# Token-norm squares first on ScalarE, and the variance products among the sums of mix layer 1: an audio-tower kernel on one core

## The chip, the cores and the metric

One core of a Trainium2 chip runs the whole program. The metric is the device time of one execution in microseconds (us); lower is better.

## The reference

The input is 64 x 4 x 256 (batch, channels, time). Three blocks follow one another, all with 64 features and 32-bit floats:

```python
# mix block: 8 steps of a neighbour recurrence in time, in both directions, each (time x 64) @ (64 x 64)
for _ in range(8):
    up   = relu(a + shift_r(up)   @ W2.T + b2)
    down = relu(a + shift_l(down) @ W2.T + b2)
h = relu(c + (shift_r(up) @ W4.T + b4) + (shift_l(down) @ W4.T + b4))
# attention block on layernorm(h): the "token norm" is this layernorm
q, k, v, gates = projections(layernorm(h))
out = sigmoid(o) * (M q) / max(|n q|, 1e-6)     # gated linear recurrence over time
h = h + out / sqrt(mean(out * out) + 1e-8) * norm_scale
# 8 experts on layernorm(h), weighted by a softmax over a batch mean
h = h + ffn(layernorm(h))
```

## The kernel before

The 64 batch rows are worked in G = 8 groups of 8. A "turn" of the program works on three groups at a time: turn `it` runs the mix block of group `it`, the token norm and attention of group `it - 1` (`att`), and the closing norms of group `it - 2` (`late`). Turns 2 to 7 have all three; turn 8 has no mix block, and `late` in it and in turn 9 is true without `mix`. After the turns come the experts.

Every engine has its own instruction stream, written out by hand with semaphores, so the order of `turn` in each engine's function is the order of its work. TensorE issues what is written under `@block.tensor`, ScalarE under `@block.scalar`, VectorE (DVE) under `@block.vector`.

*Mix layer.* The mix block's state stands in U, its sums in the four PSUM banks TB[0..3]. One layer is `layer`: bank sums 0 and 1 (`bank_sum`, L839, 32-bit), the input products 0 and 1 (`inputs`, L821, bf16), then the same for banks 2 and 3. The ReLU of banks 0 and 2 runs on ScalarE (L551), that of 1 and 3 on VectorE (L1309) in layers 0 to 4; layers 5 to 7 are all on ScalarE. The ReLU of a bank waits for the bank's input product, the next layer's sum of a bank for its ReLU.

*Quarters of the array.* Each product is 64 x 64 and takes a quarter of TensorE's array. It is issued for both halves of the rows (`r` = 0 and 1): with the output in the same half, the two take the quarters of one diagonal; with the halves exchanged they take the other diagonal. `SWAPPED[k, late]` names the banks whose sums exchange halves in layer k: banks 1 and 3, and in a late turn's layer 3 also bank 2. `turned` keeps account of which half a bank's state lies in. A product of 32-bit floats is recorded as two passes, so a `bank_sum` leaves four records and a bf16 input product two.

*Token norm.* `center` (L894) subtracts the mean: half h goes to QB[h]. ScalarE squares it into SQ (L626). `same_half` with `mean_mat` (L901) gives the variance in QB[2 + h], both halves on the same diagonal. ScalarE takes the logarithm (L639) and exponential (L643), VectorE multiplies (XC_IS, L1412), and TensorE projects (L874). ScalarE reads the first projection with L656 (gate f), then L660, a table load (L662), tanh (L665) and on; VectorE scans L660's result (L1422).

*Attention output's norm.* ScalarE squares HR into SQL (L619). In turns with mix, its mean (`rms`, also L901) is issued inside layer 3: `rms(0)`, bank sum 3, `rms(1)`, bank sum 2, then both input products. Later VectorE adds it up (L1428), ScalarE takes L679 and L683, GpSimd multiplies (L476), and VectorE updates HH (L1479), which TensorE centres again (L894).

ScalarE's order at the start of a turn is: ReLU of layer 0 (banks 0, 2); the two squares SQL (L619); the two squares SQ (L626); ReLU of layer 1; L639 x2; L643 x2; ReLU of layer 2; L656 x2; L660 x2; table load.

Of the kernel before, what the change touches and what calls it, by code (L numbers as in the profile page):

```python
# [46 lines left out]
def build(nc, x, tok_in, tok_W2, tok_W4, Wq, bq, Wk, bk, Wv, bv,  # L47
          Wg, bg, input_bias, norm_scale, Wr, br, W1, b1, g1, be1, m1, v1, W2, b2, g2, be2, m2, v2, Wo, bo, out):
    with ExitStack() as ctx:
        def sb(name, shape):  # L50
            return ctx.enter_context(nc.sbuf_tensor(name, shape, F32))
# [6 lines left out]
        mean_mat = sb("mean_mat", [P, P])  # L58
# [45 lines left out]
        SQ = sb("SQ", [P, PC])  # L104
# [69 lines left out]
        QB = [QBALL[:, 512 * j:512 * j + 512] for j in range(4)]  # L174
# [8 lines left out]
        def hs(h):  # L183
            return slice(HC * h, HC * h + HC)
# [4 lines left out]
        def rowsof(ap, c=T):  # L189
            return ap.rearrange("p (n c) -> p n c", c=c)  # L190
# [79 lines left out]
        def after(engine, semaphore, count):  # L270

            if not isinstance(count, int) or count > 0:
                engine.wait_ge(semaphore, count)
# [8 lines left out]
        ahead = {n: sem("ahead_" + n) for n in ("l1_mm", "h1", "l2_mm", "h2")}  # L282

        SWAPPED = {(k, late): (1, 3) for k in range(1, 8) for late in (False, True)}
        SWAPPED[3, True] = (1, 2, 3)
        turned = {(j, k, late): sum(j in SWAPPED[i, late] for i in range(1, k)) % 2
                  for j in range(4) for k in range(1, 9) for late in (False, True)}

# [246 lines left out]
        def _(act):  # L535
# [11 lines left out]
            def relu(it, k):  # L547

                for j in range(4) if k in ON_ACT else (0, 2):
                    act.wait_ge(s["mix_mm"], 32 * it + 4 * k + j + 1)  # L550
                    nc.scalar.activation(U3[:, 2 * j:2 * j + 2, 1:T + 1], rowsof(TB[j][:, :]), ACT.Relu)\  # L551
                        .then_inc(s["relu_a"], 1)
# [53 lines left out]
            def turn(it, mix, att, late, plain=False):  # L606
                a, l = it - 1, it - 2
# [5 lines left out]
                if mix:  # L613
                    after(act, s["fin_mm"], 2 * it)
                    relu(it, 0)
                if late:
                    for h in range(2):
                        act.wait_ge(s["hr_out"], 2 * l + h + 1)
                        nc.scalar.activation(SQL[:, hs(h)], HR[:, hs(h)], ACT.Square).then_inc(s["sqo_out"], 1)  # L619
                if att:  # L620
                    if not plain:
                        after(act, s["ik_out"], 2 * a)
                        after(act, s["u_out"], 2 * a)
                    for h in range(2):
                        act.wait_ge(s["lnc_mm"], 2 * a + h + 1)
                        nc.scalar.activation(SQ[:, hs(h)], QB[h][:, :], ACT.Square).then_inc(s["sq_out"], 1)  # L626
# [20 lines left out]
                    ahead_h2(0)  # L647
                if mix:
                    relu(it, 2)
                if att and plain:  # L650
                    att_plain(a, ga)
                if att and not plain:
# [89 lines left out]
                if mix:  # L742
                    act.wait_ge(s["fin_mm"], 2 * it + 1)
                    nc.scalar.activation(hh(gm, 0), TB[0][:, :], ACT.Relu).then_inc(s["h1_a"], 1)

            turn(0, True, False, False)
            act.wait_ge(derived, 3)
            turn(1, True, True, False)

            act.wait_ge(setup_out, 8)  # L750
# [6 lines left out]
            act.wait_ge(rows_rs, 1)  # L757
            nc.scalar.activation(v_rows, v_rows, ACT.Exp, scale=-0.5).then_inc(rows_rs, 1)
            turn(2, True, True, True)
            for it in range(3, G):  # L760
                turn(it, True, True, True)
# [31 lines left out]
            for i in range(N_PARKED + 1, len(made)):  # L793
                h1(i)
                F, p = made[i - 2] // EP, made[i - 2] % EP
# [6 lines left out]
        def _(pe):  # L802
# [13 lines left out]
            def inputs(k, j, buf, late):  # L816


                for r in range(2):
                    out_half = r ^ (j in SWAPPED[k, late] if k else j % 2)  # L820
                    mm = pe.matmul(TB[j][half[out_half], :], w_in[D * r:D * r + KA, 0, :],  # L821
                                   XB[D * r:D * r + KA, buf, 512 * j:512 * j + 512], start=(k == 0), stop=True)
                mm.then_inc(s["mix_mm"], 1)
# [10 lines left out]
            def bank_sum(it, k, j, late):  # L834

                relu_done(pe, it, k - 1, j)
                for r in range(2):
                    down = r ^ turned[j, k, late]
                    pe.matmul(TB[j][half[r ^ (j in SWAPPED[k, late])], :], w2T[half[r], D * r:D * r + D],  # L839
                              U3[half[r], 2 * j:2 * j + 2, 2 * down:2 * down + T], start=True, stop=False)  # L840

            def layer(it, k, buf, late, beside=None):

                for p in range(2):
                    if p == 1 and late and k == 3:
                        for h, j in enumerate((3, 2)):
                            beside(h)
                            bank_sum(it, k, j, late)
                    else:
                        for j in (2 * p, 2 * p + 1):  # L850
                            bank_sum(it, k, j, late)
                    for j in (2 * p, 2 * p + 1):
                        inputs(k, j, buf, late)
# [44 lines left out]
            def same_half(bank, mat, src, done):  # L898

                for r in range(2):  # L900
                    mm = pe.matmul(bank[half[r], :], mat[half[r], D * r:D * r + D], src[half[r], :],  # L901
                                   start=True, stop=True)
                mm.then_inc(done, 1)
# [62 lines left out]
            def experts_in(t, banks, done):  # L966
                F = t // EP
                for i in range(2):
                    for k in range(2):
                        r, e = k, k ^ i  # L970
                        mm = pe.matmul(banks[k][half[e], :], fw1[half[r], t % EP, D * e:D * e + D],  # L971
                                       XN2[half[r], HC * F:HC * F + HC], start=True, stop=True)
                        if i == 1:
                            mm.then_inc(done, 1)

            def experts_mid(t, hidden, banks, done):
                for k in range(2):
                    for e in range(2):
                        mm = pe.matmul(banks[k][half[e ^ k], :], fw2[half[e], t % EP, D * e:D * e + D],  # L979
                                       hidden[half[e], k, :], start=True, stop=True)  # L980
                    mm.then_inc(done, 1)

            def ahead_step(i, done=0):

                if i < N_AHEAD:
                    after(pe, ahead["h1"], 2 * (done + i))
                    experts_in(stored[i], TB[0:2], ahead["l1_mm"])
                if i > 0:
                    j = i - 1
                    pe.wait_ge(ahead["h1"], 2 * (done + j) + 2)  # L990
                    after(pe, ahead["h2"], 2 * (done + j))
                    experts_mid(stored[j], H1[j % 2], TB[2:4], ahead["l2_mm"])

            def turn(it, mix, att, late, plain=False):
                a, l = it - 1, it - 2
# [5 lines left out]
                buf = 0 if plain else it % 2  # L1001
# [14 lines left out]
                if last_late:  # L1016
                    pe.wait_ge(range_max, 1)
                    pe.wait_ge(s["den_sq"], 2 * G - 1)
                    pe.transpose(QB[0][0:1, 0:P], wide_f[:, 0:1], ident[:, :]).then_inc(range_mm, 1)
                    ahead_step(5)  # L1020
                if mix:
                    layer(it, 1, buf, late)
                if att:
                    for h in range(2):
                        pe.wait_ge(s["sq_out"], 2 * a + h + 1)
                        if not plain:
                            after(pe, s["hr_out"], 2 * a + h - 1)
                        same_half(QB[2 + h], mean_mat, SQ[:, hs(h)], s["var_mm"])
                if last:
                    pe.wait_ge(s["den_sq"], 2 * G - 2)  # L1030
                    ahead_step(1)
                if mix:
                    layer(it, 2, buf, late)
# [11 lines left out]
                if mix:  # L1045
                    layer(it, 3, buf, late, rms)
# [90 lines left out]
                if att and not plain:  # L1137
                    for n in range(SB):
                        values(a, n)

            turn(0, True, False, False)

            pe.wait_ge(att_loaded, 16 * N_ATT)
# [3 lines left out]
            pe.wait_ge(setup_out, 8)  # L1147
            pe.wait_ge(mats, 9)
            turn(1, True, True, False)
            turn(2, True, True, True)  # L1150

            pe.wait_ge(folded, 2)
# [548 lines left out]
```

## Time and profile before

| | |
|---|---|
| median of 3 runs | 570.88 us (570.59 to 572.76) |
| the profiled execution | 571.19 us |
| its span, first to last instruction | 569.4 us |
| TensorE matmul busy | 533.9 us, 94% |
| VectorE busy | 401.1 us, 70% |
| ScalarE busy | 378.9 us, 67% |
| mean granted TensorE clock | 0.973 of full |

The profile records one execution. A turn in the middle takes about 42.8 us of the span. Busy shares are means over the whole span; matmul records overlap where products share the array, so TensorE's share is no measure of how full it is.

### The profile page before, as it was taken

How to read it: one execution, taken by the hardware profiler on the slowest of the kernel's cores; microseconds unless marked ns; L12 is line 12 of the kernel's file. 1: busy time of each engine (PE TensorE's matmuls, PEld its weight loads, DVE VectorE, ACT ScalarE, POOL GpSimd, SP SyncE). 2: the span in 40 equal slices, each digit the busy share in tenths (PEclk: the TensorE clock that was granted, in tenths of full speed). 3: DMA queues.
4: the chain of work that ended last, by engine and by line, in shares of the span. 5: the costliest groups of instructions: out<-in, count | busy, mean ns of one | idle time of the engine just before them, and what ended most of it. 6: DMA issues, size and time to landing. Idle time of an engine off the chain costs nothing.

```text
span 569.4 us, 11816 instructions
## 1 busy us (share of the span) xinstructions
PE 533.9 (94%) x4698; PEld 239.6 (42%) x4698; DVE 401.1 (70%) x699; ACT 378.9 (67%) x671; POOL 142.5 (25%) x156
## 2 busy tenths in 40 slices
PE   6999979999999999999999998885999999999995
PEld 5534434444454454454454442342543333333331
DVE  6348768957967967967967955955268888667665
ACT  1668659849859859859859859947344554555551
POOL 9400300250160160160160160160032322313210
PEclk8999989999999999999999999979699999999998
DMA  3450000000000000000000000000001221221122
GB/s 70 86 96 2 1 22 1 2 22 2 1 22 1 2 22 2 1 22 2 1 1 2 1 2 1 0 2 5 3 1 24 33 39 23 35 39 20 20 38 39
DMA packets 41146, 10.05 MB, mean 18 GB/s; under 512 B 39669, under 2 KB 39837, under 8 KB 41085
## 3 DMA queue, kind: packets, MB, share of 16 engines
q1 hardware_dynamic: 39941, 8.32, 8.3%
q0 software_dynamic: 768, 0.69, 0.6%
q8 instruction: 40, 0.66, 0.5%
q10 hardware_dynamic: 376, 0.21, 0.2%
q14 instruction: 21, 0.17, 0.1%
HBM read 4.62 MB, written 4.59 MB: 16 GB/s over the span
## 4 chain that ended last, share of the span: by engine, by line
PE 70%; DVE 17%; ACT 5%; issue 5%; DMA 1%; ACTq 0%; DVEq 0%
PE TB L839 12%; PE QB L1209 9%; PE TB L971 9%; PE TB L979 5%; PE TB L949 4%; PE QB L979 4%; PE QB L874 3%; PE QB L894 3%; PE TB L821 3%; PE QB L901 3%; PE QB L918 2%; PE TB L901 2%; DVE U L1309 2%; DVE AT L1328 2%; ACT LF_UT L656 2%
## 5 line engine op out<-in xcount | busy, mean ns | idle before, releaser
L839 PE MATMUL TB<-U,w2T 64*64 64x512 f32 x896 | 146.8, 608 | 4.6 <-DVE U L1309 4.3
L551 ACT ACTIVATE U<-TB 128x512 f32<-128x512 f32 x176 | 96.7, 596 | 49.6 <-PE TB L821 49.2
L772 ACT ACTIVATE E<-TB,bn_t 128x512 f32<-128x512 f32 x112 | 70.8, 683 | 68.0 <-PE TB L971 68.0
L821 PE MATMUL TB<-X,w_in 42*64 42x512 bf16 x512 | 75.0, 388 | 4.3 <-DMA X<-x_parts_by_row 2.8
L971 PE MATMUL TB<-XN,fw 64*64 64x512 f32 x512 | 69.8, 600 | 4.0 <-issue 3.7
L839 PEld LDWEIGHTS TB<-U,w2T 64*64 64x64 f32 x896 | 49.2, 135 | 43.6 <-issue 18.1
L1309 DVE TENSOR_SCALAR U<-TB 128x512 f32<-128x512 f32 x80 | 52.4, 685 | 17.2 <-PE TB L821 17.2
L874 PE MATMUL QB<-XC_IS,wproj 64*64 64x512 f32 x384 | 61.6, 604 | 2.9 <-ACT LI L665 2.7
L1209 PE MATMUL QB<-E,fwo 64*64 64x512 f32 x224 | 58.0, 590 | 0.8 <-DVE E L1639 0.8
L1209 PE MATMUL QB<-E,fwo_sw 64*64 64x512 f32 x224 | 57.3, 590 | 0.0
L476 POOL TENSOR_TENSOR RSL<-HR,RSL 128x512 f32<-128x512 f32 x14 | 17.6, 1279 | 144.7 <-ACT RSL L683 144.7
L1639 DVE SCALAR_TENSOR_TENSOR E<-QB,t_neg,AT 128x512 f32<-128x512 f32 x54 | 38.1, 747 | 21.8 <-PE QB L979 21.8
L484 POOL TENSOR_TENSOR IK<-NN,M 128x512 f32<-128x512 f32 x16 | 20.1, 1274 | 121.9 <-DVE NN L1513 121.9
L1639 DVE SCALAR_TENSOR_TENSOR E<-TB,t_neg,AT 128x512 f32<-128x512 f32 x56 | 39.4, 746 | 15.0 <-PE TB L979 15.0
L531 POOL TENSOR_TENSOR XC_IS<-XC_IS,HR 128x512 f32<-128x512 f32 x15 | 19.1, 1274 | 102.3 <-DVE XC_IS L1647 102.3
L979 PE MATMUL TB<-E,fw 64*64 64x512 f32 x296 | 41.3, 605 | 0.6 <-ACT E L772 0.3
L821 PEld LDWEIGHTS TB<-X,w_in 42*64 42x64 bf16 x512 | 23.4, 108 | 36.5 <-issue 31.6
L949 PE MATMUL TB<-U,w4T 64*64 64x512 f32 x128 | 36.6, 608 | 0.2
L971 PEld LDWEIGHTS TB<-XN,fw 64*64 64x64 f32 x512 | 19.7, 133 | 37.9 <-ACT E L772 23.0
L1328 DVE TENSOR_TENSOR AT<-QB,causal 128x384 f32<-128x384 f32 x64 | 32.4, 547 | 2.0 <-PE QB L918 1.3
L874 PEld LDWEIGHTS QB<-XC_IS,wproj 64*64 64x64 f32 x384 | 18.8, 131 | 32.6 <-ACT LI L665 10.0
L1209 PEld LDWEIGHTS QB<-E,fwo 64*64 64x64 f32 x224 | 16.9, 133 | 32.2 <-issue 24.5
(252 smaller groups left out, 948.1 us busy)
## 6 DMA issues: line engine op xcount, KB each, us to landing
result<-V SPq DMA_DIRECT2D x64, 64.0 KB, 1.8
X<-x_parts_by_row SPq DMA_DIRECT2D x45, 48.0 KB
XN<-in_ffn_v SPq DMA_DIRECT2D x2, 256.0 KB, 4.6
XN<-in_ffn_g SPq DMA_DIRECT2D x2, 256.0 KB, 7.9
x_parts_by_row<-XN SPq DMA_DIRECT2D x3, 112.0 KB, 2.8
fw<-in_ffn_W POOLq DMA_DIRECT2D x2, 128.0 KB, 3.9
XN<-in_x SPq DMA_DIRECT2D x1, 224.0 KB, 2.8
X<-x_parts_by_row ACTq DMA_DIRECT2D x3, 48.0 KB
```

The source lines that it names most:

```text
L551: nc.scalar.activation(U3[:, 2 * j:2 * j + 2, 1:T + 1], rowsof(TB[j][:, :]), ACT.Relu)\
L772: nc.scalar.activation(H1[i % 2][:, k, :], TB[k][:, :], ACT.Relu, bias=bn_t[:, 0, p:p + 1]).then_inc(b["h1"], 1)
L821: mm = pe.matmul(TB[j][half[out_half], :], w_in[D * r:D * r + KA, 0, :], XB[D * r:D * r + KA, buf, 512 * j:512 * j + 512], start=(k == 0), ...
L839: pe.matmul(TB[j][half[r ^ (j in SWAPPED[k, late])], :], w2T[half[r], D * r:D * r + D], U3[half[r], 2 * j:2 * j + 2, 2 * down:2 * down + T ...
L874: mm = pe.matmul(bank[half[r ^ h], :], wproj[half[r], PROJ[p], :], XC_IS[half[r], hs(h)], start=True, stop=True)
L949: mm = pe.matmul(TB[j % 2][half[j // 2], :], w4T[half[r], :], U3[half[r], 2 * j:2 * j + 2, 2 * down:2 * down + T], start=start, stop=False)
L971: mm = pe.matmul(banks[k][half[e], :], fw1[half[r], t % EP, D * e:D * e + D], XN2[half[r], HC * F:HC * F + HC], start=True, stop=True)
L979: mm = pe.matmul(banks[k][half[e ^ k], :], fw2[half[e], t % EP, D * e:D * e + D], hidden[half[e], k, :], start=True, stop=True)
L1209: mm = pe.matmul(QB[r][half[k], :], (fwo, fwo_sw)[k][half[r], p, :], src[half[r], k, :], start=(p == 0), stop=(p == EP - 1))
L1309: nc.vector.tensor_scalar(U3[:, 2 * j:2 * j + 2, 1:T + 1], rowsof(TB[j][:, :]), 0.0, None, ALU.max)\
L1328: nc.vector.tensor_tensor(AT[:, SB * (bb % 2) + bb // 2, :], QB[SCORE_BANK[bb]][:, 0:3 * C], causal[:, :], ALU.mult)\
L1639: nc.vector.scalar_tensor_tensor(out=rowsof(v[:, k, :]), in0=rowsof(bank[k] if bank else v[:, k, :]), scalar=t2_neg[:, k, t % EP:t % EP + ...
```

## The change

Three edits work together. ScalarE's two squares of the attention output (L619) move, in turns with mix, from ahead of the token norm's squares to behind the ReLU of layer 2, ahead of L656. TensorE's two variance products leave their place behind layer 1 and go among the sums of its banks 3 and 2, in late turns with mix, in the order variance 0, bank sum 3, variance 1, bank sum 2. And bank 2's sum of layer 1 exchanges halves in late turns. The number of instructions and of bytes stays what it was.

```diff
-        SWAPPED[3, True] = (1, 2, 3)
+        SWAPPED[1, True] = SWAPPED[3, True] = (1, 2, 3)
@@ ScalarE, turn
                 if mix:
                     after(act, s["fin_mm"], 2 * it)
                     relu(it, 0)
-                if late:
+                def squares_out():
                     for h in range(2):
                         act.wait_ge(s["hr_out"], 2 * l + h + 1)
                         nc.scalar.activation(SQL[:, hs(h)], HR[:, hs(h)], ACT.Square).then_inc(s["sqo_out"], 1)
+
+                if late and not mix:
+                    squares_out()
...
                 if mix:
                     relu(it, 2)
+                if late and mix:
+                    squares_out()
@@ TensorE, layer
                 for p in range(2):
-                    if p == 1 and late and k == 3:
+                    if p == 1 and late and beside:
                         for h, j in enumerate((3, 2)):
                             beside(h)
                             bank_sum(it, k, j, late)
@@ TensorE, turn
-                if mix:
-                    layer(it, 1, buf, late)
-                if att:
-                    for h in range(2):
-                        pe.wait_ge(s["sq_out"], 2 * a + h + 1)
-                        if not plain:
-                            after(pe, s["hr_out"], 2 * a + h - 1)
-                        same_half(QB[2 + h], mean_mat, SQ[:, hs(h)], s["var_mm"])
+                def variance(h):
+                    pe.wait_ge(s["sq_out"], 2 * a + h + 1)
+                    if not plain:
+                        after(pe, s["hr_out"], 2 * a + h - 1)
+                    same_half(QB[2 + h], mean_mat, SQ[:, hs(h)], s["var_mm"])
+
+                among_sums = mix and late and not plain
+                if mix:
+                    layer(it, 1, buf, late, variance if among_sums else None)
+                if att and not among_sums:
+                    for h in range(2):
+                        variance(h)
```

## Rows read from the trace of the kernel before

**Rows 1.** The page: busy time by engine, and the chain that ended last by engine.

```profile
PE 533.9 (94%) x4698; PEld 239.6 (42%) x4698; DVE 401.1 (70%) x699; ACT 378.9 (67%) x671; POOL 142.5 (25%) x156
...
PE 70%; DVE 17%; ACT 5%; issue 5%; DMA 1%; ACTq 0%; DVEq 0%
```

**Rows 2.** Timeline of ScalarE, turns 3 and 4: start us, us, what, [idle before, releaser].

```profile
169.50 1.15 ACT L619 ACTIVATE SQL<-HR 128x512 f32<-128x512 f32 x2
...
211.31 1.09 ACT L551 ACTIVATE U<-TB 128x512 f32<-128x512 f32 x2 [2.76 <-PE TB L821]
212.28 1.15 ACT L619 ACTIVATE SQL<-HR 128x512 f32<-128x512 f32 x2
213.32 1.08 ACT L626 ACTIVATE SQ<-QB 128x512 f32<-128x512 f32 x2
214.28 1.10 ACT L551 ACTIVATE U<-TB 128x512 f32<-128x512 f32 x2
...
216.21 0.60 ACT L639 ACTIVATE RS_FS<-QB 128x512 f32<-128x512 f32 x1 [0.20 <-PE QB L901]
216.71 1.14 ACT L643 ACTIVATE RS_FS<-RS_FS 128x512 f32<-128x512 f32 x2
217.74 1.21 ACT L551 ACTIVATE U<-TB 128x512 f32<-128x512 f32 x2
219.29 0.69 ACT L656 ACTIVATE LF_UT<-QB,cols 128x512 f32<-128x512 f32 x1 [0.33 <-PE QB L874]
```

**Rows 3.** Windows: turn 4, busy us and instructions of each engine, then clock.

```profile
211.20:253.90 42.70, 42.13 (x392) 20.45 (x384) 33.00 (x58) 34.21 (x63) 11.29 (x10) 1.00 0.04 9
```

**Rows 4.** The chain in order of time, turn 4: start us, us, what.

```profile
218.32 0.88 PE QB L874 x4
219.29 1.45 ACT LF_UT L656 x4
220.74 0.53 ACT LF_UT L660
221.35 0.69 DVE NC_ L1422
...
233.36 0.65 DVE HH L1479
234.15 1.74 PE QB L894 x8
```

**Rows 5.** Timeline of VectorE, turn 4.

```profile
217.36 1.29 DVE L1412 TENSOR_TENSOR XC_IS<-QB,RS_FS 128x512 f32<-128x512 f32 x2 [1.92 <-ACT RS_FS L643]
...
221.35 2.34 DVE L1422 TENSOR_TENSOR_SCAN NC_<-reset,LF_UT 128x512 f32<-128x512 f32 x2 [1.51 <-ACT LF_UT L660]
```

**Rows 6.** Timeline of TensorE, turn 4, layer 3's second pair of banks.

```profile
221.33 0.38 PE L821 MATMUL TB<-X,w_in 42*64 42x512 bf16 x2
...
221.55 0.60 PE L839 MATMUL TB<-U,w2T 64*64 64x512 f32 x2
...
223.26 0.60 PE L821 MATMUL TB<-X,w_in 42*64 42x512 bf16 x4
```

**Rows 7.** Timeline of TensorE, turn 4, from the centring to the first projection.

```profile
211.26 1.03 PE L894 MATMUL QB<-HH,center_mat 64*64 64x512 f32 x8
...
213.47 1.03 PE L839 MATMUL TB<-U,w2T 64*64 64x512 f32 x6
...
214.28 0.59 PE L901 MATMUL QB<-SQ,mean_mat 64*64 64x512 f32 x2
...
215.57 0.59 PE L901 MATMUL QB<-SQ,mean_mat 64*64 64x512 f32 x2
...
218.16 2.05 PE L874 MATMUL QB<-XC_IS,wproj 64*64 64x512 f32 x14
```

**Rows 8.** Turn 2: timelines of ScalarE and TensorE, and a window.

```profile
84.52 0.60 ACT L551 ACTIVATE U<-TB 128x512 f32<-128x512 f32 x1 [1.54 <-PE TB L821]
...
88.72 0.69 ACT L656 ACTIVATE LF_UT<-QB,cols 128x512 f32<-128x512 f32 x1 [0.33 <-PE QB L874]
...
80.69 0.78 PE L839 MATMUL TB<-U,w2T 64*64 64x512 f32 x2 [4.27 <-DVE U L1309]
...
84.24 0.51 PE L821 MATMUL TB<-X,w_in 42*64 42x512 bf16 x2
...
81.00:84.00 3.00, 3.00 (x22) 1.57 (x18) 0.92 (x2) 0.60 (x1) 0.00 (x0) 0.51 0.00 0
```

## The prediction

> **What bounds the kernel now.** I read the page first: TensorE's matmuls are busy 94% of the span and 70% of the last chain is TensorE, with VectorE and ScalarE far behind [rows 1]. That is a mean, so I went to one turn. Turn 4 lasts 42.8 us, as the distance of the same ScalarE squares in turns 3 and 4 shows (212.28 − 169.50) [rows 2], at a granted clock of 1.00 [rows 3]. The chain in order of time then shows who sets the pace inside it [rows 4]: up to the first projection it is TensorE, but there it crosses to ScalarE (L656 at 219.29, L660) and to VectorE (L1422 at 221.35), stays on VectorE through L1479 and returns to TensorE at 234.15. VectorE's timeline confirms the crossing: it stood idle 1.51 us before L1422 and ScalarE's L660 released it [rows 5]. So **the start of L656 on ScalarE** carries the rest of the turn, and every microsecond by which it moves is one of the turn's. The ScalarE timeline [rows 2] shows what stands ahead of it: from 212.28 to 219.29 an almost closed queue, with 0.20 us idle before the second L639 and 0.33 before L656, both waiting for TensorE. The question is where the change puts L656.
>
> **The squares SQL.** They move from one place ahead of L656 to another place ahead of L656. ScalarE's work up to L656 is unchanged: 2 x 0.52 = 1.04 us for the pair (213.32 − 212.28) [rows 2], taken away at 212.28 and put back at the end. The move pays only if the work that comes forward can use the time. What waits for SQL is `rms` in layer 3, which comes after L656's result anyway, so its delay is free: by the sum below SQL is done before 220.2 and L656, which frees the bank that `rms(0)` writes, by about 220.9, and layer 3's second pair of banks began only at 221.55 [rows 6]. Were that cover gone, each 0.1 us of lateness would hold up TensorE's layer 3 by as much.
>
> The Trainium skill (ScalarE: Activation LUTs, Rules for kernel authors) budgets about 0.3 us per ACTIVATE plus 0.83 ns per element, 0.72 us here; two squares in the queue are 1.04 us apart in this trace, so its figure doesn't hold for queued work, and with it the pair would cost 1.45 instead of 1.04 at both places, which leaves the difference between the two places at nothing.
>
> **The squares SQ and the variance.** Centring ends at 211.26 + 1.03 = 212.29 [rows 7], so SQ starts at about 212.33, not 213.32, and the pair takes 0.96 (214.28 − 213.32) [rows 2]: ready at 212.9 and 213.4. Before, the variance ran on one diagonal alone, four passes 0.43 us apart from 214.28 to 215.57 (1.29 / 3) [rows 7]. Now variance 0 runs beside bank sum 3 from 213.2, variance 1 from 214.07, and the last pass ends about 215.1 instead of 215.57 + 0.59 = 216.16. That part does what it says.
>
> **What the new order delays.** ScalarE is in order, and its next work behind SQ is the ReLU of layer 1, banks 0 and **2**. Bank 2's sum used to run beside bank 3's; now it follows it on the same diagonal, and its input product comes after. The trace has this very pattern in layer 3 [rows 6]: bank 3's sum begins at 221.55, as soon as the preceding input product (221.33) leaves the diagonal, and the two last input products at 223.26, 1.71 us later, the first being bank 2's. In layer 1 bank 3's sum begins at 213.47 [rows 7] and nothing moves that: its ReLU is the same and its quarters come free when they did. So bank 2's input product begins at 213.47 + 1.71 = 215.18, lasts 0.38 [rows 6], and with 0.04 to 0.05 for the semaphore (216.16 to L639 at 216.21) ScalarE's ReLU of bank 2 starts at **215.60**. Before it was the second of the pair begun at 214.28, at about 214.76. ScalarE stands idle from about 214.0 to 215.60, where L639 (variance long or nearly there) queues behind the ReLU.
>
> **The sum for a turn.** From 215.60 ScalarE has, before L656 [rows 2]: one ReLU 0.48 (half of 212.28 − 211.31), two L639 at 0.49 each (216.71 − 216.21), two L643 at 1.03 (217.74 − 216.71), two ReLUs 0.97, and now the two SQL squares 1.04: 4.50 us. L656 starts at 220.10 against 219.29: **+0.81 us**. No wait inside the block shortens it: layer 2's last input product is done by about 217.9, its ReLU begins about 218.6; XC_IS is made from about 217.7 (217.36 before [rows 5]), the first projection runs from about 218.5 (218.16 before [rows 7]) and ends by 219.5, before 220.10. As a check, the whole queue: from 212.28 to L656 its work is the same, it held some 1.1 us of waits before (the 0.20 and 0.33 among them), and would hold 1.9 now, of which 1.7 ahead of the ReLU of bank 2.
>
> What follows shifts whole. VectorE's L1422 waits for L660, VectorE has no idle interval on the chain from there to L1479, and TensorE's L894 at 234.15 waits for that [rows 4]. TensorE's own saving (the variance begins 1.08 us earlier, 213.20 against 214.28) ends in a wait at the first projection.
>
> **The six turns.** The new order holds in turns 2 to 7. Turns 3 to 7 repeat turn 4. Turn 2 differs: TensorE had waited 4.27 us and worked at about half clock (0.51) [rows 8]. There bank 2's sum takes the place of the input product at 84.24 (bank 3 is done then): two passes, 0.43 each and some 0.15 more while the clock is low, the input product at 85.25, the ReLU at 85.67, L656 at 85.67 + 4.50 = 90.17 against 88.72: +1.45. Together 5 x 0.81 + 1.45 = **5.5 us**. On the profiled execution's own 571.19 (span 569.4 and 1.8 around it) that is 576.7; it lay 0.3 above the median of the runs, so for the median I say **576.4 us**.
>
> The bounds, with the six turns alike. Below: if the ReLU of bank 2 came no later than now (214.76), L656 would start at 214.76 + 4.50 = 219.26, no change. Halfway, 0.4 a turn, gives 573.3. Above: if 0.20 and 0.33 of idle time stayed beside the new wait, 1.33 a turn, 579.2.
>
> **Rivals.**
>
> *Faster, TensorE's relief counts.* The variance no longer holds a diagonal alone, and TensorE is the busiest engine [rows 1]. If no new wait came and both of ScalarE's waits for it vanished (0.20 + 0.33 [rows 2]), the turn would lose 0.53 us, six turns 3.2: 567.7. The point that decides is the start of ScalarE's ReLU of layer 1, bank 2: before 219.29 − 4.50 = 214.79 the turn gets shorter, after it longer. For it speaks that ScalarE waits for TensorE twice now; against it that the ReLU depends on the second of two sums in series on one diagonal [rows 6]. Chance 7%. The Trainium skill (Perfetto Trace Analysis, Identifying the Most-Contended Engine) says to optimise the engine with the highest occupancy first, while it warns that matmul busy time is a poor measure for TensorE; read naively with the 94%, it would give this rival, and the chain here crosses to ScalarE.
>
> *No change.* The input product of bank 2 comes early enough, or the queue recovers the loss behind L656: 570 to 572. Against it, VectorE's chain without idle time. Chance 8%.
>
> *Slower still, the clock falls.* TensorE would now wait about 0.4 us before the first projection and some 0.6 before the third. After its 4.27 us idle in turn 2 the granted clock stood at 0.51 (1.2 GHz) over 3 us [rows 8]; such a stretch costs at least 1.5 us. In all six turns it would be 9 more, 585. The Trainium skill (TensorE: Matmul & The Clock Gate, HAM oscillation) describes kernels that fall back to the low clock at every wait between bursts; turn 2 here agrees, the shorter waits of turn 4 passed at 1.00 [rows 3]. Chance 4%.
>
> *Forecast*, slower by 0.4 to 1.33 a turn: 81%.
>
> **How the numbers follow.** A measurement of this kernel tells about 0.5%, 2.9 us, from no change. Slower by more than that: forecast and clock, 85%, less 2 for a forecast that ends small: 0.83. Within: 0.10. Faster: 0.07. The range goes from 573.0 to 579.5 and leaves out the rivals at both ends.
>
> **What would show it.** In turn 4 of the changed kernel: SQ directly behind layer 0's ReLU; ScalarE idle about 1.6 us before the second ReLU of layer 1, released by the input product L821; no idle time before L656, SQL right ahead of it; VectorE's idle time before L1422 near 2.0 us; a turn of 43.6 us. It is wrong if L656 still waits for the projection, if bank 2's ReLU starts less than 1.3 us after bank 0's, or if the turn's length doesn't follow L656.

## The result, and the profile after

| | before | changed |
|---|---|---|
| median, lowest and highest of 4 runs | 570.74 us (570.28 to 572.76) | 579.50 us (577.18 to 583.05) |
| changed to before | | 1.0145, 95% interval 1.0101 to 1.0189 |
| the profiled execution | 571.19 us | 583.05 us |
| its span | 569.4 us | 581.3 us |
| mean granted TensorE clock in it | 0.973 | 0.964 |

The change makes the kernel slower by 1.45%. The forecast was 576.4 us, the range 573.0 to 579.5: the median lies on its upper edge. Measured again later, the changed kernel gave 578.23 us against 570.63, a ratio of 1.0136 (1.0108 to 1.0165).

Turn 4 again, ScalarE's timeline of the changed kernel. Its turn 4 begins 4.52 us later in the span (215.83 against 211.31), so 4.52 has to be taken off to compare with [rows 2]. L629, L642, L646, L661 are the former L626, L639, L643, L656.

```profile
172.22 1.08 ACT L551 ACTIVATE U<-TB 128x512 f32<-128x512 f32 x2 [2.76 <-PE TB L826]
...
215.83 1.08 ACT L551 ACTIVATE U<-TB 128x512 f32<-128x512 f32 x2 [2.75 <-PE TB L826]
216.94 1.08 ACT L629 ACTIVATE SQ<-QB 128x512 f32<-128x512 f32 x2
218.00 0.60 ACT L551 ACTIVATE U<-TB 128x512 f32<-128x512 f32 x1
220.13 0.60 ACT L551 ACTIVATE U<-TB 128x512 f32<-128x512 f32 x1 [1.53 <-PE TB L826]
220.62 1.08 ACT L642 ACTIVATE RS_FS<-QB 128x512 f32<-128x512 f32 x2
221.57 1.16 ACT L646 ACTIVATE RS_FS<-RS_FS 128x512 f32<-128x512 f32 x2
222.61 1.09 ACT L551 ACTIVATE U<-TB 128x512 f32<-128x512 f32 x2
223.56 1.18 ACT L619 ACTIVATE SQL<-HR 128x512 f32<-128x512 f32 x2
224.60 0.71 ACT L661 ACTIVATE LF_UT<-QB,cols 128x512 f32<-128x512 f32 x1
```

The squares SQ start right behind layer 0's ReLU. Then ScalarE stands idle 1.53 us before the ReLU of layer 1, bank 2, which starts at 220.13, that is 215.61 in before's time; from there the queue is closed up to L661, at 220.08 in before's time. The distance between the same ReLU in turns 3 and 4 is 43.61 us, against 42.78.

TensorE's timeline shows the reason and the wait that the saving ended in (L906 is the variance, L844 a bank sum, L826 the input product, L879 the projection):

```profile
217.72 0.59 PE L906 MATMUL QB<-SQ,mean_mat 64*64 64x512 f32 x2
...
217.99 0.60 PE L844 MATMUL TB<-U,w2T 64*64 64x512 f32 x2
...
219.01 0.59 PE L906 MATMUL QB<-SQ,mean_mat 64*64 64x512 f32 x2
...
219.70 0.39 PE L826 MATMUL TB<-X,w_in 42*64 42x512 bf16 x2
...
222.99 2.10 PE L879 MATMUL QB<-XC_IS,wproj 64*64 64x512 f32 x14 [0.53 <-DVE XC_IS L1421]
```

The variance runs beside bank 3's sum (217.99), and its last pass starts at 219.01, 1.08 us earlier in the turn than before [rows 7]. Bank 2's input product comes at 219.70, 1.71 us behind the start of bank 3's sum, as in layer 3 [rows 6]. And TensorE then waits 0.53 us for XC_IS where it had gone straight on.

VectorE's timeline, the row that answers to L1422 of [rows 5]: idle 1.96 us before it, not 1.51. The HR products (L1557) at both ends make the turn, 43.61 us long.

```profile
215.51 0.69 DVE L1557 TENSOR_TENSOR HR<-QB,EO 128x512 f32<-128x512 f32 x1 [0.59 <-PE QB L941]
...
226.70 2.34 DVE L1431 TENSOR_TENSOR_SCAN NC_<-reset,LF_UT 128x512 f32<-128x512 f32 x2 [1.96 <-ACT LF_UT L665]
...
259.12 0.69 DVE L1557 TENSOR_TENSOR HR<-QB,EO 128x512 f32<-128x512 f32 x1 [0.59 <-PE QB L941]
```

The same products of before, 42.78 us apart:

```profile
211.00 0.69 DVE L1548 TENSOR_TENSOR HR<-QB,EO 128x512 f32<-128x512 f32 x1 [0.59 <-PE QB L936]
...
253.78 0.69 DVE L1548 TENSOR_TENSOR HR<-QB,EO 128x512 f32<-128x512 f32 x1 [0.59 <-PE QB L936]
```

Windows of the changed kernel: its turn 4, and a stretch behind turn 8 (columns as in [rows 3]).

```profile
215.80:259.40 43.60, 42.08 (x392) 20.85 (x387) 33.08 (x58) 34.07 (x63) 11.29 (x10) 1.00 0.03 9
403.50:427.40 23.90, 23.11 (x96) 11.95 (x100) 4.61 (x11) 6.30 (x10) 0.13 (x1) 0.50 0.01 2
```

The clock stays at 1.00 in the turn. But behind turn 8, where the experts begin, TensorE works for 23.9 us at 0.50 (1.2 GHz). Before had such a stretch there too, a shorter one:

```profile
398.50:408.70 10.20, 10.20 (x47) 6.31 (x42) 1.33 (x6) 2.74 (x5) 0.00 (x0) 0.50 0.02 4
```

So the 11.9 us between the two profiled spans divide as follows, each part measured from one turn's last HR product to another's: up to the end of turn 1, +1.7 (the changed kernel's profile has low-clock stretches of 3.4 us near 11 and near 35, before's one of 6.8 near 10, so the difference isn't explained by their sum); turns 2 to 7, **+5.3** (270.38 against 265.09); turn 8, −1.0 (before had 6.8 us of low clock there, the changed kernel 3.4); behind it, +5.9. Only the second part lies where the code was changed. The others are those of one pair of profiles; e9 to e11 show how far they vary.

### The profile page after: what moved, and what is told of

Same layout as the page of the kernel before. It is cut to its first block, busy times and chain, and to the rows that moved or that the text cites. A ratio compares the mean times of both kernels' runs of the same rounds, so it can differ in the third digit from the quotient of the medians.

```text
span 581.3 us, 11816 instructions
## 1 busy us (share of the span) xinstructions
PE 540.3 (93%) x4698; PEld 239.8 (41%) x4698; DVE 401.1 (69%) x699; ACT 378.2 (65%) x671; POOL 142.7 (25%) x156
## 4 chain that ended last, share of the span: by engine, by line
PE 68%; DVE 18%; issue 5%; ACT 4%; SPq 3%; DMA 1%; DVEq 0%; POOL 0%; POOLq 0%
PE TB L976 9%; PE QB L1218 9%; PE TB L844 9%; PE TB L984 5%; PE QB L879 5%; PE QB L984 4%; PE TB L954 3%; PE QB L899 3%; PE QB L906 3%; PE QB L923 2%; PE TB L906 2%; DVE U L1318 2%; PE TB L826 2%; DVE AT L1337 2%; PE QB L935 1%
## 5 line engine op out<-in xcount | busy, mean ns | idle before, releaser
L844 PE MATMUL TB<-U,w2T 64*64 64x512 f32 x896 | 148.5, 608 | 4.8 <-DVE U L1318 4.3
L826 PE MATMUL TB<-X,w_in 42*64 42x512 bf16 x512 | 76.6, 383 | 2.9 <-DMA X<-x_parts_by_row 1.8
L976 PE MATMUL TB<-XN,fw 64*64 64x512 f32 x512 | 71.3, 616 | 4.2 <-issue 3.9
L879 PE MATMUL QB<-XC_IS,wproj 64*64 64x512 f32 x384 | 61.9, 606 | 8.6 <-ACT LI L670 5.2
L1318 DVE TENSOR_SCALAR U<-TB 128x512 f32<-128x512 f32 x80 | 52.5, 685 | 23.9 <-PE TB L826 23.9
L844 PEld LDWEIGHTS TB<-U,w2T 64*64 64x64 f32 x896 | 50.5, 135 | 44.5 <-issue 16.6
L826 PEld LDWEIGHTS TB<-X,w_in 42*64 42x64 bf16 x512 | 23.1, 107 | 36.0 <-issue 28.4
L879 PEld LDWEIGHTS QB<-XC_IS,wproj 64*64 64x64 f32 x384 | 18.8, 131 | 39.8 <-ACT LI L670 12.7
L1431 DVE TENSOR_TENSOR_SCAN NC_<-reset,LF_UT 128x512 f32<-128x512 f32 x16 | 18.7, 1212 | 16.6 <-ACT LF_UT L665 16.6
```

The costliest lines, as they stand in the source:

```text
L879: mm = pe.matmul(bank[half[r ^ h], :], wproj[half[r], PROJ[p], :], XC_IS[half[r], hs(h)], start=True, stop=True)
L1318: nc.vector.tensor_scalar(U3[:, 2 * j:2 * j + 2, 1:T + 1], rowsof(TB[j][:, :]), 0.0, None, ALU.max)\
```

## The experiments

"Turn" is the distance between the last HR products of two middle turns in the profiled execution: 42.79 us before (42.78 between some turns), 43.61 changed. "To the scan" is the distance from the last HR product (turn 4's beginning) to the scan that waits for L660: 10.35 before, 11.19 changed.

### The changed kernel again (e1)

No edit.

> The changed kernel once more, unchanged, to see how its time and its low-clock stretches vary. The theory of the prediction (T1: the ReLU of layer 1, bank 2, comes 1.3 us later and the squares SQL stand ahead of the first gate's activation, nothing else): turns 3 to 7 each take 43.6 us against 42.8, and the time is 5 to 6 us above before, 576 to 577. The added theory (T2: besides, the shifted program meets more low-clock time behind the turns): turns again 43.6, but 577 to 583, with the surplus over 5.5 us in the experts' part, where the granted clock is at half for longer than the 10 us of before.

578.23 us (577.27 to 579.79, 6 runs). Turns of 43.61 again, turns 2 to 7 together 270.40, and 17.1 us of low clock behind turn 8, from 403.2. Turns 3 to 7 repeat to 0.02 us; the rest varies.

### Only the squares moved (e2)

Against the kernel before; TensorE is left alone.

```diff
-                if late:
-                    for h in range(2):
+                def squares_out(hs_=range(2)):
+                    for h in hs_:
...
+                if late and not mix:
+                    squares_out()
...
                 if mix:
                     relu(it, 2)
+                if late and mix:
+                    squares_out()
```

> Only ScalarE's part: SQL moves behind the ReLU of layer 2, the variance stays behind layer 1. T1: the variance starts at the same time (TensorE's diagonal is taken until then), nothing is gained ahead, and the 1.04 us of SQL, less the waits of about 0.45 they fill, goes in front of L656: +0.58 us a turn, 3.5 us in all, 574.4. Rival (the ScalarE move alone explains nothing, all is bank order): 571.

574.63 us, ratio 1.0061 (1.0027 to 1.0094). Turns of 43.38, +0.59 where +0.58 was worked out. In the timeline of ScalarE both logarithms now wait for the variance, 0.26 and 0.20 us (before only the second did), as it comes no earlier than before; and the squares stand between the ReLU and L661:

```profile
216.03 0.60 ACT L642 ACTIVATE RS_FS<-QB 128x512 f32<-128x512 f32 x1 [0.26 <-PE QB L906]
216.82 0.60 ACT L642 ACTIVATE RS_FS<-QB 128x512 f32<-128x512 f32 x1 [0.20 <-PE QB L906]
...
219.46 1.14 ACT L619 ACTIVATE SQL<-HR 128x512 f32<-128x512 f32 x2
220.50 0.68 ACT L661 ACTIVATE LF_UT<-QB,cols 128x512 f32<-128x512 f32 x1
```

The squares alone, without a variance that can use the time, are a loss.

### Only the variance moved (e3)

Against the changed kernel; TensorE keeps the changed order, the squares go back ahead of SQ.

```diff
-                if late and not mix:
+                if late:
                     squares_out()
...
-                if late and mix:
-                    squares_out()
```

> Only TensorE's part: the variance among the sums of layer 1's banks 3 and 2 with bank 2 exchanged, while SQL stays ahead of SQ. T1: variance 0 and so bank sum 3 start 0.5 us later (SQ is late), the ReLU of bank 2 at about 216.1 in the clock of before's turn 4, the first projection about 0.8 later: +0.8 us a turn, 5 us, 576. Rival (TensorE's relief counts): below 570.9.

579.60 us, ratio 1.0168 (1.0133 to 1.0203). Turns of 43.72, +0.94 against +0.8 expected. Timeline of ScalarE:

```profile
219.06 0.60 ACT L551 ACTIVATE U<-TB 128x512 f32<-128x512 f32 x1 [1.28 <-PE TB L824]
...
223.11 0.69 ACT L659 ACTIVATE LF_UT<-QB,cols 128x512 f32<-128x512 f32 x1 [0.47 <-PE QB L877]
```

The late ReLU is there (1.28 us idle before it), and now the projection is late too. TensorE's part alone brings a loss, not a gain. The two parts aren't added up: 0.59 and 0.94 alone, 0.82 together.

### Before, with a padded queue (e4)

```diff
                         act.wait_ge(s["hr_out"], 2 * l + h + 1)
+                        if mix and not plain:
+                            nc.scalar.activation(SQL[:, hs(h)], HR[:, hs(h)], ACT.Square).then_inc(s["sq_pad"], 1)
+                            act.wait_ge(s["sq_pad"], 2 * l + h + 1)
                         nc.scalar.activation(SQL[:, hs(h)], HR[:, hs(h)], ACT.Square).then_inc(s["sqo_out"], 1)
```

> The kernel before with each of the squares SQL in turns 2 to 7 done twice, one behind the other: a delay of about 1.25 us of ScalarE at a turn's start, with no change in TensorE's order. T1 gives about +0.8 us a turn (part of the delay falls into waits), 5 us. T2, if any such delay meets more low-clock time behind the turns: more than 5 us in all, the surplus again in the experts' part. If the surplus of the changed kernel comes from its own bank order, this one shows none and stays at 576.

578.44 us, ratio 1.0145 (1.0117 to 1.0173). Turns of 43.85, +1.06, more than the 0.8 expected: each repeated square, waiting for the one before it, costs 0.66 us, and less of it fell into waits. With turns 2 to 7 at 270.1 (5.0 more than before) it comes to nearly the same median as the changed kernel. So a delay put in with no change in TensorE's order has a like surplus over its turns in the medians: 2.8 us (578.44 − 570.63 − 5.0), against 2.3 (578.23 − 570.63 − 5.3). In e4's own profile, a fast one of 575.0 us span, it doesn't show.

### Bank 2 first (e5)

On the changed kernel:

```diff
+                    if p == 1 and late and beside and k == 1:
+                        for h, j in enumerate((2, 3)):
+                            beside(h)
+                            bank_sum(it, k, j, late)
+                            inputs(k, j, buf, late)
+                        continue
                     if p == 1 and late and beside:
                         for h, j in enumerate((3, 2)):
```

> The changed kernel with layer 1's second pair in the order variance 0, sum 2, input product 2, variance 1, sum 3, input product 3. All is as in the change but the late ReLU of bank 2, which T1 holds for the cause: it starts at 214.75 instead of 215.60 (clock of before's turn 4), 0.85 us earlier, and L656 at 219.30, where it was before. T1: turns of 42.8 us, 571 us. Rival (the place of SQL, or the exchanged bank itself, is the cause): still 43.4 to 43.6 us a turn, 574 to 577.

571.08 us, ratio 1.0005 (0.9976 to 1.0033). Turns of 42.81. Timeline of ScalarE:

```profile
215.03 0.60 ACT L551 ACTIVATE U<-TB 128x512 f32<-128x512 f32 x1 [0.68 <-PE TB L826]
...
219.60 0.68 ACT L661 ACTIVATE LF_UT<-QB,cols 128x512 f32<-128x512 f32 x1
```

The squares stay where the change put them, bank 2 stays exchanged, the variance stays among the sums. Only the order of banks 2 and 3 and the place of bank 2's input product differ, and the whole loss of a middle turn is gone. This is the experiment that decides: the late ReLU is the cause, and L661 comes 4.57 us after it, where the forecast's block of work said 4.50. (Turn 2 took 50.80 us in this profile, with 6.8 us of low clock in it; before's turn 2 with as much took 50.07, in e11. What makes up the 0.7 wasn't looked into.)

### Bank 2 first, the squares in the gaps (e6)

On e5:

```diff
+                if among:
+                    squares_out((0,))      # ahead of relu(it, 0)
                 if mix:
                     after(act, s["fin_mm"], 2 * it)
                     relu(it, 0)
...
-                    relu(it, 1)
+                    relu(it, 1, (lambda: squares_out((1,))) if among else None)   # between banks 0 and 2
```

> As the kernel with bank 2 first, and SQL goes where ScalarE is idle: its first half ahead of layer 0's ReLU (2.8 us idle there), its second between the ReLUs of banks 0 and 2 of layer 1. T1: L656 then waits for the projection and starts at about 218.7, 0.55 us ahead of before; turns of 42.2 us, 567.5. Rival (VectorE or TensorE hold the turn elsewhere): no gain over 570.9.

569.08 us, ratio 0.9973 (0.9943 to 1.0004). Turns of 42.30, −0.49 against −0.55 expected. Timeline of ScalarE:

```profile
209.93 0.63 ACT L618 ACTIVATE SQL<-HR 128x512 f32<-128x512 f32 x1 [1.88 <-DVE HR L1568]
...
213.46 0.62 ACT L618 ACTIVATE SQL<-HR 128x512 f32<-128x512 f32 x1
214.24 0.60 ACT L553 ACTIVATE U<-TB 128x512 f32<-128x512 f32 x1 [0.15 <-PE TB L831]
...
218.29 0.69 ACT L666 ACTIVATE LF_UT<-QB,cols 128x512 f32<-128x512 f32 x1 [0.41 <-PE QB L890]
```

Both squares now lie in time that was idle. The turn is shorter in the profile by nearly what was worked out; the gain of the whole (2.9 us, if all six turns gain 0.49) can't be told from no change by its interval.

### Before, with one square ahead of the ReLU (e7)

```diff
+                if among:
+                    act.wait_ge(s["hr_out"], 2 * l + 1)
+                    nc.scalar.activation(SQL[:, hs(0)], HR[:, hs(0)], ACT.Square).then_inc(s["sqo_out"], 1)
                 if mix:
                     after(act, s["fin_mm"], 2 * it)
                     relu(it, 0)
```

> The kernel before, with the first half of SQL done ahead of layer 0's ReLU in turns 2 to 7. It frees 0.5 us of ScalarE ahead of SQ. T1: the variance on its one diagonal can't start before 214.28 whatever SQ does, so L656 stays at 219.3 and the time at 570.9, turns 42.8. Rival (ScalarE's queue is what bounds): 0.5 us a turn, 3 us, 568.

572.14 us, ratio 1.0009 (0.9976 to 1.0041). Turns of 42.79, nothing gained: half a microsecond of room on ScalarE's queue is worth nothing as long as the variance runs alone on its diagonal.

```profile
215.43 0.60 ACT L643 ACTIVATE RS_FS<-QB 128x512 f32<-128x512 f32 x1 [0.26 <-PE QB L905]
216.23 0.60 ACT L643 ACTIVATE RS_FS<-QB 128x512 f32<-128x512 f32 x1 [0.20 <-PE QB L905]
```

Set beside e6, it suggests that half of the change's idea was sound: with the variance among the sums, room on ScalarE is worth something, provided that no ReLU is made late for it.

### The first half of the norm ahead (e8)

On e6, `rs_ln` and `rs_exp` being L639 and L643 of one half:

```diff
+                def square_and_ln():
+                    squares_out((1,))
+                    after(act, s["oe_out"], 2 * a)
+                    rs_ln(0)
...
-                    relu(it, 1, (lambda: squares_out((1,))) if among else None)
+                    relu(it, 1, square_and_ln if among else None)
...
+                    if among:
+                        rs_exp(0)
+                        rs_ln(1)
+                        rs_exp(1)
```

> As the kernel with bank 2 first and SQL in the gaps, and ScalarE takes the token norm's first half ahead: logarithm of half 0 before the ReLU of layer 1, bank 2, then exponential 0, logarithm 1, exponential 1. XC_IS of half 0 is then ready 0.75 us earlier and the first projection is held by TensorE's layer 2 alone, 0.55 us earlier. T1 (the start of the first gate's activation sets the turn): turns of 41.75 us, 6.3 us below before, 564.5. Rival (VectorE or TensorE hold the turn once ScalarE is early enough): turns stay at 42.3 us.

568.26 us (565.43 to 570.12, 12 runs), ratio **0.9943 (0.9916 to 0.9970)**: faster than both kernels. Turns of 41.96, 0.83 below before, 0.2 short of what was worked out. Timelines of ScalarE and VectorE:

```profile
213.30 0.64 ACT L647 ACTIVATE RS_FS<-RS_FS 128x512 f32<-128x512 f32 x1
213.82 0.61 ACT L642 ACTIVATE RS_FS<-QB 128x512 f32<-128x512 f32 x1
214.46 0.63 ACT L647 ACTIVATE RS_FS<-RS_FS 128x512 f32<-128x512 f32 x1
215.00 1.25 ACT L553 ACTIVATE U<-TB 128x512 f32<-128x512 f32 x2
216.21 0.69 ACT L682 ACTIVATE LF_UT<-QB,cols 128x512 f32<-128x512 f32 x1
```

```profile
218.39 2.34 DVE L1458 TENSOR_TENSOR_SCAN NC_<-reset,LF_UT 128x512 f32<-128x512 f32 x2 [1.38 <-ACT LF_UT L686]
...
250.81 0.69 DVE L1584 TENSOR_TENSOR HR<-QB,EO 128x512 f32<-128x512 f32 x1 [0.59 <-PE QB L968]
```

What fell short has two parts. The two ReLUs take 1.25 us, not 1.08, as the second waits 0.17 us for TensorE's input product; the chain in order of time puts that product right ahead of it:

```profile
215.09 0.53 PE TB L847
215.63 0.02 issue
215.65 0.52 ACT U L553
216.17 0.04 issue
216.21 0.78 ACT LF_UT L682 x2
```

So in this kernel TensorE's layer 2 holds the start of L682. And the second L682 begins 0.78 us behind the first, against 0.68 before. What makes it late wasn't isolated; the second exponential follows its own logarithm after 0.64 us (213.82 to 214.46) instead of 0.49, and the second half of XC_IS waits for it.

From the scan to the turn's last HR product this is 32.42 us (250.81 − 218.39), and in the changed kernel 32.42 as well (259.12 − 226.70). In all kernels of this study it is 32.42 or 32.43. The distance to the scan alone makes the turn: 10.35 before, 11.19 changed, 10.95, 11.30, 11.43, 10.39, 9.87, 10.36 and 9.54 in e2 to e8.

### More profiles for the clock (e9, e10, e11)

Before twice and the changed kernel once, no edits.

> The kernel before, for a second profile: where does its low-clock time lie? If the surplus of the changed kernel is a matter of where the clock happens to fall, low stretches behind turn 8 vary between profiles of one kernel; if the change causes it, before shows about 10 us again and the changed kernel 17 or more.

> The changed kernel, for a third profile, as above: 17 us or more of low clock behind turn 8 if the change causes the surplus; a share of profiles near 10 us if it doesn't. Turns 43.6 us.

> The kernel before, for a third profile, as above. Turns 42.8 us.

570.18, 578.81 and 573.39 us. Turns of 42.79, 43.61 and 42.79. Windows of the low-clock stretch behind turn 8, before (e9), before (e11) and changed (e10):

```profile
397.50:407.70 10.20, 10.20 (x50) 6.31 (x42) 1.34 (x6) 2.75 (x5) 0.00 (x0) 0.50 0.02 4
```

```profile
397.10:414.20 17.10, 16.50 (x78) 8.63 (x82) 4.36 (x10) 5.03 (x8) 0.00 (x0) 0.50 0.01 2
```

```profile
402.90:420.00 17.10, 17.10 (x82) 8.56 (x82) 3.97 (x9) 5.03 (x8) 0.00 (x0) 0.50 0.01 2
```

The stretch varies between executions of one kernel: before has 10.2, 10.2 and 17.1 us, the changed kernel 23.9, 17.1 and 17.1. The long one isn't the change's alone, as the theory T2 of e1 had it: e7, with before's turns, has 17.1 us there as well, and e2 has 23.9.

Nor does the surplus always lie behind turn 8. From turn 8's last HR product to the end of the span before takes 188.2, 190.0 and 190.5 us (first profile, e9, e11), the changed kernel 194.1, 190.7 and 191.0 (first profile, e1, e10): the +5.9 of the first pair is the largest difference that these six allow. Turn 2 has low clock in it as well: with 3.4 us of it before takes 48.95 and 48.93, the changed kernel 50.37 twice; with 6.8 us 50.07 and 51.63.

## Why the prediction was right, and where its size was off

**What bounds the turn.** Right, and the same in nine kernels, before among them: L656's start sets the scan but for a tenth of a microsecond (from the one to the other 2.06 us before, 2.10 changed, 2.18 in e8), and from the scan on the turn lasts 32.42 us whatever was done ahead of it.

**The squares SQL, put back ahead of L656.** Right; alone they cost 0.59 us a turn (e2). Their delay for `rms` cost nothing, as said: behind the scan nothing is longer. The squares start 0.52 us apart in the queue; 1.04 is the pair. The budget that the prediction sets against it, of the Trainium skill (ScalarE: Activation LUTs, Rules for kernel authors), is stated for an activation whose bias is a pointer operand, and the program gives these squares no bias. Nothing in the sum rests on it.

**SQ and the variance earlier.** Right: the last variance pass starts 1.08 us earlier, 214.49 in before's time.

**The late ReLU of bank 2.** Right to 0.01 us: 215.61 in before's time, 215.60 forecast; with bank 2 first the loss is gone (e5).

**The sum for a turn.** +0.82 us measured, +0.81 forecast. L656 at 220.08, forecast 220.10. TensorE's wait at the first projection 0.53, forecast "about 0.4"; at the third 0.41, forecast "some 0.6". VectorE's idle time before the scan 1.96, forecast near 2.0.

**The six turns.** 5.3 us measured, 5.5 forecast. Turn 2 took 1.42 us more (50.37 against 48.95), forecast 1.45; this holds because both first profiles have equally long low clock in it (e11 against e1 would give 0.30). Turn 3 took 0.60 more, not 0.81: the text had turns 3 to 7 repeat turn 4, and turn 3, which begins behind the folding of the expert weights, does not quite. What absorbed the 0.2 there wasn't looked into.

**The term that was mis-sized: everything outside the turns.** The forecast added the turns' 5.5 us to the execution's own time and so put everything else at nothing, the low-clock time too; it placed the clock's possible fall inside the turns only, where the granted clock in fact stayed at 1.00 but for turn 2. Measured are +8.8 and +7.6 us of medians for 5.3 us of turns. Sorting the runs by their mean granted clock gives the size of both parts. At a mean clock of 0.970 before takes 572.8 us (mean of 9 runs) and the changed kernel 578.8 (7 runs); at 0.973 it is 571.2 (14 runs) and 577.2 (2 runs). So 6.0 us remain at equal clock, of which the turns are 5.3; the other 0.7 wasn't traced. The rest is that the mean clock is lower: 0.974 over the 66 runs of before that have it on record, 0.970 over the 11 of the changed kernel, some 5 us more at half clock. Over before's runs one microsecond more of it goes with 0.37 us more of time, so it stands for about 2 us, an estimate.

That the median still lies on the edge of the range is luck. The upper bound stood for 1.33 us a turn and the turns gave 0.82; low clock that the sum didn't have made up for it. The bound was also taken from the profiled execution's 571.19 us and the lower one from the median's 570.88; from 570.88, 1.33 a turn gives 578.9, not 579.2.

Whether the delay causes the lower clock stays open. For it: the two other kernels with turns longer by 0.9 us and more (e3, e4) average 0.968 and 0.970 as well, and e4 leaves TensorE's order alone. Against it: e8, with the shortest turns, averages 0.971, before itself shows the long stretch in one of three profiles, and so does e7, whose turns are before's. What decides the stretch behind turn 8 wasn't isolated.

**The rivals.** TensorE's relief (faster) fell at the point that the text named: the ReLU had to start before 214.79 in before's time and started at 215.61. A gain came only where the ReLU was no longer late and the squares had left the closed part of the queue (e6, e8). No change: excluded by the interval. Clock in the turns: did not happen; TensorE's new wait of 0.53 us passed at 1.00 in the window of turn 4, and turn 2 had its low clock before the change as well.

## What to carry to other kernels

Find the one start that the rest of a repeated stretch hangs on, and count what stands ahead of it in that engine's queue: moving work within the queue ahead of that point is worth only the idle time it fills. When products are set side by side on different quarters of TensorE's array, look at what used to run side by side there and now follows itself, and which in-order engine waits for that result first. A kernel whose clock varies between executions is better compared by the length of the repeated stretches that run at full clock: turns 3 to 7 here repeat to 0.02 us, while turn 2 varies by over 1 us with its low clock and whole runs by several.

## What the runs showed of the hardware

Records of products on different quarters don't always start in the order of issue, but their results seem to be released in it. Starts: before's layer 2 has a sum, bank 1's by its diagonal, at 215.15, ahead of the second half's last variance pass at 215.57 [rows 7], though it is issued behind it:

```profile
214.71 1.02 PE L901 MATMUL QB<-SQ,mean_mat 64*64 64x512 f32 x4
215.15 0.65 PE L839 MATMUL TB<-U,w2T 64*64 64x512 f32 x2
```

Releases: in before's turn 2, at the low clock, bank 0's input product is recorded from 80.70 for 0.40 us, but ScalarE, which waits for it alone, starts at 82.39. The first six records of sums, bank 1's among them and issued ahead of that input product, end at 82.33. What fits is that the input product's semaphore waited for bank 1's sum. This is one place of one trace, and no run tests it.

```profile
80.69 1.64 PE L839 MATMUL TB<-U,w2T 64*64 64x512 f32 x6 [4.27 <-DVE U L1309]
80.70 0.40 PE L821 MATMUL TB<-X,w_in 42*64 42x512 bf16 x2
```

```profile
82.39 0.60 ACT L551 ACTIVATE U<-TB 128x512 f32<-128x512 f32 x1 [4.70 <-PE TB L821]
```

The Trainium skill (TensorE: Matmul & The Clock Gate, The mechanism) says that matmuls start and end strictly in program order. The release fits that, the recorded starts across diagonals do not (ends in such records are modelled, starts are what is compared here). If releases do follow the program, a product whose result is urgent should stand in the program ahead of slower neighbours, and not only on its own quarters, as bank 2's input product does in e5.
